# TensorE routes a quarter of the first convolution's rows from turn 21, and the setup stands in turns 1 to 20

## The edit

The first convolution is cut at turn 21: turns 0 to 20 gather all four groups, turns 21 to 100 are routed, as in the second convolution. Everything that the routing needs has to be ready by then, so the breaks now stand at each of the turns 1 to 20: a block of keys at each of turns 1 to 7, the ends at 9, the routes at 10, the slots at 11, four lists of four turns each (before: three) at each of turns 12 to 18, and the split of the table into three bf16 parts with the first one-hot rows at 19 and 20. The table is loaded into SBUF at turn 12, and a second time for the second convolution. The node rows `x` that stood in that buffer are fetched again once, after the second convolution, as before.

```diff
-KEY_AT = {0: 0, 1: 1, 2: 4, 3: 2, 4: 5, 5: 3, 6: 6}
-COUNTS_OUT = 7
-ENDS_AT = 8
-ROUTES_AT = 9
-SLOTS_AT = 10
-OK_AT = 11
+KEY_AT = {1: 0, 2: 1, 3: 4, 4: 2, 5: 5, 6: 3, 7: 6}
+COUNTS_OUT = 8
+ENDS_AT = 9
+ROUTES_AT = 10
+SLOTS_AT = 11
+OK_AT = 12
 QUADS_AT = 12
-QUADS_PER = 3
+QUADS_PER = 4
+SPLIT_AT = 19
+HOTS_AT = 20
+ROUTED = 21
+FIRST = (ROUTED, 1)
...
 # GpSimd
+            def gather_turns_routed(c):
+                with pool.Fori(FIRST[c], TURNS) as i:
+                    for g in range(PEG):
+                        gather_group(i, c, g, staged_no(i, c, g))
...
+                gather_turns(ENDS_AT, ROUTED, 0)
+                pool.wait_ge(route_known, 1)
+                with pool.If(pool.value_load(route_i[0:1, 0:1])):
+                    gather_turns_routed(0)
...
 # TensorE
+            def edge_turns_routed(c):
+                pe.wait_ge(tparts_made, (c + 1) * len(T_CHUNKS))
+                pe.wait_ge(hot1_made, hot1_no(FIRST[c], c))
+                for s in range(BLOCKS):
+                    collect(FIRST[c], c, s, 1)
+                with pe.Fori((FIRST[c] - 1) // 4, CSLABS) as j:
+                    for quarter in range(4):
+                        edge_turn_routed(j * 4 + (quarter + 1), c, (quarter + 1) % 2, j * 2 + (quarter + 1) // 2, quarter)
...
-                for begin, end in SEGMENTS:
+                for i in range(1, ROUTED):
...
-                    edge_loop_slabs(0, begin, end)
+                    edge_turn(i, 0, i % 2, i // 2, (i - 1) % 4)
+                pe.wait_ge(rels_copied, QUADS)
+                with pe.If(pe.value_load(route_i[0:1, 0:1])):
+                    edge_turns_routed(0)
...
 # VectorE
-                for begin, end in SEGMENTS:
-                    if begin == ENDS_AT:
+                for i in range(1, ROUTED):
+                    if i == ENDS_AT:
                         find_ends()
...
-                    for u in quads_at(begin):
+                    for u in quads_at(i):
                         find_rank_hots(u)
-                    if begin in KEY_AT:
+                    if i == SPLIT_AT:
+                        split_table(0, 0)
+                        first_hots(0, 0)
+                    if i == HOTS_AT:
+                        split_table(0, 1)
+                        first_hots(0, 1)
+                        first_hots(0, 2)
+                    if i in KEY_AT:
...
-                    edge_turns(0, begin, end)
+                    edge_turn(i, 0, i % 2, i // 2, (i - 1) % 4)
+                with dve.If(dve.value_load(route_i[0:1, 0:1])):
+                    edge_turns_routed(0)
...
 # the queue of SyncE
+                    if i == QUADS_AT:
+                        load_table(0)
...
+                    if i == SPLIT_AT:
+                        sp.wait_ge(routes_stored, 48)
+                        sp.wait_ge(rels_stored, 16 * QUADS)
+                        first_routes(0)
```

More of the change, by code:

```diff
@@ L339, in gnn_kernel @@
         QUAD_BREAKS = range(QUADS_AT, QUADS_AT + -(-QUADS // QUADS_PER))
-        SEGMENTS = sorted({*KEY_AT, COUNTS_OUT, ENDS_AT, ROUTES_AT, SLOTS_AT, OK_AT, *QUAD_BREAKS, QUAD_BREAKS[-1] + 1, CSLABS})
-        SEGMENTS = list(zip(SEGMENTS[:-1], SEGMENTS[1:]))
+        assert QUAD_BREAKS[-1] < SPLIT_AT and (ROUTED - 1) % 4 == 0
         def half_no(i, p, h):
@@ L368, in landed, with nth_routed, hot1_no, hot2_no @@
         def landed(c, g):
-            if c not in MAXC and g == PEG:
-                return gathered_plain, c - len(MAXC)
+            if g == PEG and c > 0:
+                return (gathered_second, 0) if c in MAXC else (gathered_plain, c - len(MAXC))
             return gathered[g], c
-        def gone_no(i, s):
-            return i * BLOCKS + (s - BLOCKS)
+        def nth_routed(i, c, more):
+            return i * 1 + (1 - FIRST[c] + c * (TURNS + more - FIRST[0]))
+        def hot1_no(i, c):
+            return nth_routed(i, c, 2)
+        def hot2_no(i, c):
+            return nth_routed(i, c, 1)
+        def routed_no(i, c):
+            return nth_routed(i, c, 0)
+        def gone_no(i, c, s):
+            return i * BLOCKS + (s + (c * (TURNS + 1 - FIRST[0]) - FIRST[c]) * BLOCKS)
+        def route_no(pairs, c, par):
+            return pairs + (1 - (FIRST[c] - 1) // 2 + c * len(range(FIRST[0] - 1 + par, TURNS + 2, 2)))
+        def staged_no(i, c, g):
+            return i * PEG + (c * (GROUPS + GPI) + (FIRST[c] + 1 - c) * GPI - (FIRST[c] + 1 - c) * PEG + g + 1)
         T_CHUNKS = [(t, min(t + B, HI)) for t in range(0, HI, B)]
@@ L408, in edge_turn, with edge_turns, edge_loop, edge_loop_ends @@
                              scanned[:, par, :, :].rearrange("p s d -> p (s d)")).then_inc(scanned_stored[par], 16)
-            def edge_loop(c, ends=False):
+            def edge_turns(c, begin, end):
+                with sp.Fori(begin, end) as j:
+                    for q in range(4):
+                        edge_turn(j * 4 + (q + 1), c, (q + 1) % 2)
+            def edge_loop(c):
                 if c in MAXC:
-                    if c > 0:
-                        sp.wait_ge(es_made, es_no(0, c, 0))
+                    sp.wait_ge(es_made, es_no(0, c, 0))
                     load_attr(0, c, 0)
                 edge_turn(0, c, 0, first=True)
-                for begin, end in SEGMENTS if ends else [(0, CSLABS)]:
-                    if ends and begin == COUNTS_OUT:
+                edge_turns(c, 0, CSLABS)
+            def edge_loop_ends():
+                load_attr(0, 0, 0)
+                edge_turn(0, 0, 0, first=True)
+                for i in range(1, ROUTED):
+                    if i == COUNTS_OUT:
                         store_counts()
-                    if ends and begin == ENDS_AT:
+                    if i == ENDS_AT:
                         sp.wait_ge(bad_known, 1)
@@ L422, in edge_loop, with load_table @@
                             exchange_counts()
[L423 to L426, removed]
-                        for u in quads_at(begin):
[L428 to L439, removed]
+                    if i == SLOTS_AT:
+                        sp.wait_ge(slots_copied, 1)
+                        sp.dma_start(routes[0:TURNS, SLOTS:ROUTE], slot_rows[:, :]).then_inc(routes_stored, 16)
+                    if i == QUADS_AT:
+                        load_table(0)
+                    for u in quads_at(i):
+                        sp.wait_ge(rels_copied, u + 1)
+                        of = quad_groups(u)
+                        skip = 1 if u == 0 else 0
+                        sp.dma_start(routes[of[0] + skip - 1:of[-1], 0:SLOTS].rearrange("i (s r) -> s i r", s=BLOCKS),
+                                     rel_rows[:, skip:len(of), :]).then_inc(rels_stored, 16)
+                    if i == SPLIT_AT:
+                        sp.wait_ge(routes_stored, 48)
+                        sp.wait_ge(rels_stored, 16 * QUADS)
+                        first_routes(0)
+                    edge_turn(i, 0, i % 2)
+                sp.wait_ge(route_known, 1)
+                with sp.If(sp.value_load(route_i[0:1, 0:1])):
+                    edge_turns_routed(0)
+                with sp.Else():
+                    edge_turns(0, (ROUTED - 1) // 4, CSLABS)
+            def load_table(c):
                 for h in range(2):
@@ L443, in edge_loop_routed, with load_route, first_routes, restore_nodes @@
                 sp.dma_start(xs[:, 0:HI, :], table[0:HI * P, :].rearrange("(t p) d -> p t d", p=P)).then_inc(table_in, 16)
+            def load_route(i, par):
+                sp.dma_start(route[:, par, :], routes[ds(i, 1), :].to_broadcast([P, ROUTE])).then_inc(route_in[par], 16)
+            def first_routes(c):
+                load_route(FIRST[c] - 1, 0)
+                load_route(FIRST[c], 1)
+            def edge_turns_routed(c):
+                sp.wait_ge(hot1_made, hot1_no(FIRST[c], c))
+                load_route(FIRST[c] + 1, 0)
+                with sp.Fori((FIRST[c] - 1) // 4, CSLABS) as j:
+                    for q in range(4):
+                        i = j * 4 + (q + 1)
+                        sp.wait_ge(hot2_made, hot2_no(i, c))
+                        load_route(i + 2, (q + 1) % 2)
+                        edge_turn(i, c, (q + 1) % 2)
+            def edge_loop_routed(c):
+                load_table(c)
+                first_routes(c)
                 sp.wait_ge(es_made, es_no(0, c, 0))
                 load_attr(0, c, 0)
[L446 to L449, removed]
                 edge_turn(0, c, 0, first=True)
[L451 to L456, removed]
+                edge_turns_routed(c)
+            def restore_nodes():
                 sp.wait_ge(xs_cleared, 1)
@@ L567, in gather_turns, with await_table, gather_edges, gather_edges_ends @@
                         gather_group(i, c, g, group_no(i, c, g) + (c * GPI + 1))
-            def gather_edges(c, ends=False):
+            def gather_turns_routed(c):
+                with pool.Fori(FIRST[c], TURNS) as i:
+                    for g in range(PEG):
```

(105 more changed lines are left out.)

123 lines of the change are left out of this document (53 added, 70 removed).

## What the kernel has to compute

```python
def _egnn_conv(x, src, dst, edge_attr, W_msg, W_edge, W_root, b):
    msg = x[src] @ W_msg + edge_attr @ W_edge
    agg = jax.ops.segment_max(msg, dst, num_segments=x.shape[0])
    agg = jnp.where(jnp.isneginf(agg), 0.0, agg)
    return agg + x @ W_root + b
...
h = jnp.maximum(_layernorm(x, axis=-1), 0.0)
c1 = leaky_relu(_egnn_conv(h, src, dst, edge_attr, W1_msg, W1_edge, W1_root, b1))
c2 = leaky_relu(_egnn_conv(c1, src, dst, edge_attr, W2_msg, W2_edge, W2_root, b2))
x = x + c2
# two mean convolutions over the same graph follow, on layernorm(x)
```

## Baseline

| | before |
|---|---|
| median of 3 runs | 4671.65 us (4664.92 to 4674.32) |
| the profiled execution, its time | 4676.23 us |
| its span | 4674.5 us |
| TensorE matmul busy | 3263.3 us (70%) |
| GpSimd busy | 2902.8 us (62%) |
| VectorE busy | 2804.5 us (60%) |
| ScalarE busy | 2233.6 us (48%) |
| indirect DMAs that gather rows | 2832, 966 ns each, 2735.4 us |

### One profiled run, no edit

One profiled execution on the slowest core, in us unless ns is written; L12 is line 12 of the kernel. 1 busy time (PEld: TensorE's weight loads), 2 busy tenths in 40 slices (PEclk: granted clock), 3 DMA queues, 4 the chain that ended last, 5 costly groups with the idle time before them and its releaser, 6 DMA issues.

```text
span 4674.5 us, 87634 instructions
## 1 busy us (share of the span) xinstructions
PE 3263.3 (70%) x23263; PEld 2177.9 (47%) x23263; DVE 2804.5 (60%) x9820; ACT 2233.6 (48%) x6482; POOL 2902.8 (62%) x3012
## 2 busy tenths in 40 slices
PE   5444544445444544445798889888988895899999
PEld 4211211112222221115566666666666664777777
DVE  4666655656556555551888888888888886411111
ACT  3545444444545444442566666666666664200000
POOL 5777777777777777775676767667776775300000
PEclk8767566666768676665899999999999997799999
DMA  4343343433343333433444444444444444566776
GB/s 126 107 121 107 104 117 107 121 108 112 107 119 109 108 111 108 121 108 100 123 146 132 146 146 138 136 147 142 133 145 140 146 133 130 186 239 230 258 275 222
DMA packets 219055, 655.74 MB, mean 140 GB/s; under 512 B 81348, under 2 KB 86195, under 8 KB 199571
## 3 DMA queue, kind: packets, MB, share of 16 engines
q1 hardware_dynamic: 109926, 422.19, 26.5%
q0 software_dynamic: 95232, 148.07, 15.2%
q10 hardware_dynamic: 13612, 82.69, 4.3%
HBM read 405.81 MB, written 246.90 MB: 140 GB/s over the span
## 4 chain that ended last, share of the span: by engine, by line
PE 37%; issue 19%; POOL 18%; DMA 11%; DVE 11%; ACT 3%; DVEq 1%; POOLq 0%; SPq 0%; ACTq 0%
POOL rows L560 16%; PE psum L1018 13%; PE psum L1136 8%; PE psum L1087 7%; DMA rows<-table,idx 5%; DMA slabs<-new_slab 5%; PE psum L1077 4%; DVE win_key L1387 3%; PE psum L1098 3%; DVE scanned L1402 2%; POOL agg L618 2%; ACT lo_off L823 2%; PE psum L994 2%; DVE rank_hot L1552 1%; PE psum L1216 1%
## 5 line engine op out<-in xcount | busy, mean ns | idle before, releaser
L560 POOL DMA_INDIRECT rows<-table,idx x2832 | 2735.4, 966 | 1038.7 <-issue 818.2
L1136 PE MATMUL psum<-win_key,win_lo 128*128 128x392 bf16 x3200 | 824.1, 390 | 1109.3 <-DVE win_key L1387 750.8
L1387 DVE TENSOR_SCALAR win_key<-iota_k,keyT 128x392 bf16<-128x392 f16 x3200 | 1094.5, 342 | 26.0 <-PE psum L1136 24.8
L1136 PEld LDWEIGHTS psum<-win_key,win_lo 128*128 128x128 bf16 x3200 | 293.9, 107 | 1689.5 <-DVE win_key L1387 891.9
L823 ACT ACTIVATE lo_off<-iota_k,loT 128x128 f16<-128x128 f16 x3200 | 1020.9, 392 | 33.9 <-issue 30.1
L1393 DVE TENSOR_TENSOR psum<-rows,psum 128x384 f32<-128x384 f32 x708 | 397.2, 561 | 1055.6 <-issue 373.6
L1402 DVE SCALAR_TENSOR_TENSOR scanned<-scanned,maskf,psum 128x96 f32<-128x96 f32 x3232 | 980.6, 303 | 5.0 <-issue 1.0
L844 ACT CAST new_slab<-psum 128x392 bf16<-128x392 f32 x800 | 388.9, 486 | 1198.3 <-PE psum L1136 996.3
L1077 PE MATMUL psum<-w_edge,attr 128*128 128x384 f32 x1620 | 809.0, 599 | 30.0 <-DMA attr<-in_attr_s_dram 29.0
L1018 PE MATMUL psum<-hparts,slab 128*128 128x288 bf16 x4804 | 594.3, 287 | 0.7 <-ACT root L740 0.7
L1018 PEld LDWEIGHTS psum<-hparts,slab 128*128 128x128 bf16 x4804 | 471.9, 98 | 121.1 <-ACT root L740 1.0
(11 more groups left out here) (182 smaller groups left out, 1778.7 us busy)
## 6 DMA issues: line engine op xcount, KB each, us to landing
slab<-slabs SPq DMA_DIRECT2D x100, 1568.0 KB, 6.7
scanned_rows<-scanned SPq DMA_DIRECT2D x202, 768.0 KB
slabs<-new_slab ACTq DMA_DIRECT2D x50, 1568.0 KB
attr<-in_attr_s_dram SPq DMA_DIRECT2D x204, 256.0 KB
rows<-table,idx POOLq DMA_INDIRECT x2832, 2.5
route<-routes SPq DMA_DIRECT2D x103, 320.0 KB
table<-msg SPq DMA_DIRECT2D x20, 240.0 KB
out_dram<-xs ACTq DMA_DIRECT2D x9, 240.0 KB
```

The lines of the kernel that those rows point to most:

```text
L560: pool.indirect_dma_start(rows[:, g, k, :], None, table, bass.IndirectOffsetOnAxis(ap=idx[:, g, k:k + 1], axis=0)).then_inc(landed(c, g)[0 ...
L1136: last = nc.tensor.matmul(ps_win[w % 2][:, 0:KEYS], win_lo[:, w % 2, r, :], win_key[:, w % 2, r, :], start=r == 0, stop=r == WCH - 1)
L1387: return nc.vector.tensor_scalar(win_key[:, w % 2, r, :], iota_k[:, 1:], keyT[:, ds(at, 1)], None, ALU.is_equal)
```

## Timing with the edit

Change in run time: -3.1%.

The changed kernel takes 4525.12 us (median of 4, 4520.58 to 4531.92) where the kernel before takes 4669.4 us beside it: the ratio is 0.9692, with a 95% interval of 0.968 to 0.9704, so 3.1% faster, some 144 us. The profiled execution took 4520.58 us (span 4518.8 us); the two profiled spans lie 155.7 us apart, as the one before was on the long side of its runs and this one on the short side.

The account below looks back on a forecast made before the run. The prediction took GpSimd's issue of gathers to bound the first convolution and TensorE the routed turns of the second. From 4672 us it took 270 for routed turns and added 120 for breaks: 4522 us, range 4475 to 4575 us.

Parts of the forecast that it names:

- GpSimd's issue of gathers bounds the first convolution: First convolution before the change: 397 gathers in 500 us, 20.15 us for a turn of 16, VectorE busy 60%.
- 80 turns at the pace of the second convolution, -270 us: Turns 21 to 100 of the first convolution should run at 16.78 us a turn: 80 x 3.37 us less.
- the feared way to a slower kernel: TensorE's clock stays low in the first convolution's routed turns, time near 5490 us; slower by over 0.2% had chance 0.04.
- The breaks, +120 us: Setup work that must each fit into one early turn and does not: about 120 us back, all on the path.
- The keys of the slabs: A block of keys takes about 10 us, about 3.5 us more in each of seven turns: 25 us.
- ends, routes and slots: Setup in the early turns of the first convolution, estimated at 15 us together.
- The lists for the routing: 26 lists, 4 us each; four make 16 us and a turn of about 29 us: seven such turns, 62 us more.
- the first collects: The first six collects, at a clock that has not yet risen: 20 us more.
- The 10 us hidden by the ring: The ring of four groups was to hide some 10 us of the cost of the breaks.
- The room of 7.4 us a turn: A plain turn costs VectorE 12.7 us, which leaves 7.4 us a turn for a break.
- Before, the breaks cost nothing: In the kernel before, a break had four turns of room and so cost nothing.
- TensorE sets the pace of the routed turns: In the second convolution's routed turns, 16.78 us each, TensorE is busy 89% at clock 0.96 and sets the pace.

## Afterwards

### Why the prediction was right

**The main cause.** The change made 80 turns of the first convolution shorter, from 20.15 to 16.8 us, by taking four of sixteen gathers off GpSimd, and paid for it with setup work (breaks) that no longer fits into its turns. In the traces the 80 turns took 263.6 us less, the first 20 turns 102.0 us more and the rest 6.1 us more. With the breaks alone and no routing the kernel took 4763.87 us against 4673.3: 91 us slower, and 239 us slower than with the routing as well.

**GpSimd's issue of gathers bounds the first convolution: right.** With twelve gathers a turn instead of sixteen and nothing routed, in the kernel before, late turns took 15.07 us, which is twelve gathers at 1.256 us as sixteen make 20.1 us, and the kernel 4300.04 us.

**80 turns at the pace of the second convolution, -270 us: right.** The first routed turn took 23.1 us, the other 79 took 16.77 us on the mean; together 263.6 us less, or 270 us without what the first routed turn took over the others. The granted clock, the feared way to a slower kernel, was 0.86 in the first routed turn and 0.96 over the others.

**The breaks, +120 us: the mechanism was right, and the sum partly by luck.** The forecast was that VectorE's setup work overflows the room of its turn and then holds up the gathers. The traces have 102.0 us in turns 1 to 20 and 6.3 us in the first routed turn, 108 us for 120. The keys of the slabs were put at 25 us and measured 29.0; ends, routes and slots at 15 us, measured 11.1; the split of the table and the first one-hot rows at 10 us, measured 9.6. The lists for the routing were put at seven turns with four lists each, 62 us, and measured 57.8, but there are only 26 lists: six turns had four and the seventh two, one of them for a single turn. Five of the six took 29.4 us on the mean, as forecast (29); the first, which also has the kernel's own test whether it may route and the load of the table, took 33.7 us, and the seventh 17.2 us. One turn too many and one turn too cheap nearly cancelled. The first picking of rows out of the table (the first collects), at a clock not yet risen, was put at 20 us and measured 6.3, the excess of the first routed turn over the others. The 10 us hidden by the ring, the buffers through which the gathers run ahead of the adds, show as 5.5 us in the turn behind the last block of keys.

**That the cost is overflow, and not a fixed cost of each list,** was shown by halving the lists of a break: thirteen turns with two lists each took 7.4 us more than before, where the seven with up to four took 57.8 us more, and that kernel took 4503.87 us, although it routes eight turns fewer. The room of 7.4 us a turn was reckoned from the sum of VectorE's mean durations, 12.7 us; these overlap, and its busy time is 10.3 us a turn. The estimate held all the same, as VectorE also waits for TensorE in such a turn.

**"Before, the breaks cost nothing": not quite.** With all breaks moved to the first 20 turns, and no routing, turns 25 to 100 took 11.7 us less than in the kernel before: the old breaks had cost that much there. So some of the 264 us that turns 21 to 100 gave back is the end of those breaks and not routing.

**"TensorE sets the pace of the routed turns": this step failed.** It was read from 89% busy, and did not enter the sum, which took the pace as measured. With 48 of the 72 matmuls that spread the picked rows left out of each routed turn, TensorE was busy 1.3 us less in a turn of the first convolution, and the turns shrank by only 0.4 us there and by 0.3 us in the second. The store of each finished block of the adjacency matrix (slab), which ScalarE waits for before it writes the next, holds up the turns around it, once in four: without that wait the turns went from 16.79 to 16.17 us and the kernel from 4525.12 to 4478.39 us. Gathers (15.1 us a turn), TensorE's work (14.9 us busy in 16.8), VectorE's (14.0 us busy) and the hold lie close together, and no one of them bounds alone. With both left out a turn still took 15.96 us: 19.0 us for the first of every four and 15.0 us for the others. What makes the first one long stays open.

**The rest, +6.1 us: not foreseen, and no more than the spread.** The part behind turn 100 took from 4.5 us less (the breaks alone) to 8.8 us more (without the hold) than before in kernels whose code is alike there.

**The sum.** In the traces it is -270 + 108 + 6 = -156 us, where -270 + 120 = -150 us was forecast; between the medians it is 144 us. That the time came out within 3 us (4525.12 for 4522) is closer than the terms, one of which was off by 14 us.

### What to carry to other kernels

To move a known stage earlier, take its pace as measured in its own stretch of the trace: what is measured there holds again (16.8 us in both), even where one is wrong about what sets it. Work in the shadow of another engine is free only up to the room of the turn that it stands in: compare each break with what its engine has free in one turn and with how far the buffers let the bounding engine run ahead, not the total with the total. And a busy share of 89% is no proof of a bound: take work off that engine before believing it.

### What the runs showed of the hardware

- VectorE resumes late behind the branch that closes a long loop body: in the routed loop of the changed kernel's first convolution its next register instruction started 2.9 us after the branch (2.8 to 3.2 us), on the mean of 19 passes, each a body of four turns with 458 recorded instructions. In the kernel with the breaks alone the same pause was 2.9 us with 393 instructions in the body, and in the changed kernel's loops with bodies of 18 and 66 instructions it was 0.2 to 0.3 us. In the loops with 393 instructions the turns kept the gathers' pace (20.0 us), so it cost nothing there, where VectorE has room. The Trainium skill, "Advanced Engine Details and Errata", section "Control Flow Timing", gives about 108 ns for a compare-and-branch; the branch's own record is 0.06 us here, and the pause is more than twenty times the page's figure, so the branch itself is not what takes the time. The Trainium skill, "Advanced Engine Details and Errata", section "ISA Cache", says that there are only two cache lines of 256 instructions. If a long body had to be fetched again on each pass, that would be such a pause; no run here shows whether it is.
- The mean durations of VectorE's instructions do not add up to its time: in the first convolution before, 16 x (0.351 + 0.302) + 4 x 0.564 = 12.7 us a turn, and 10.3 us busy in the window from 1800 to 2110 us.
- The granted clock of TensorE was 0.64 in the six turns with four lists, 0.76 in turns 18 to 20, at 53% and 38% busy, 0.86 in the first routed turn at 93%, and 0.96 over the other routed turns at 90% busy. These are means over stretches in which it stands at one of two levels, 1.2 GHz (0.5) and 2.4 GHz (1.0). It went to the upper level at 609.6 us, in the first routed turn, after TensorE had been busy without a gap from 606 us, and had been at the lower one from 585.7 us.
